# Unread products in TensorE's waits, and the low parts of the first counts moved from GpSimd to VectorE

**Trace summary.** The page is one execution under the profiler, slowest core; times in us unless marked ns, Lnnn a source line. Parts: engine busy times, 40 slices in busy tenths (PEclk is TensorE's granted clock), DMA queues, the critical chain, the costliest instruction groups (busy, mean ns, idle before and its releaser), DMA issues.

```text
span 1004.0 us, 13429 instructions
## 1 busy us (share of the span) xinstructions
PE 829.0 (83%) x4363; PEld 650.7 (65%) x4363; DVE 739.8 (74%) x1474; ACT 489.9 (49%) x889; POOL 363.6 (36%) x243
## 2 busy tenths in 40 slices
PE   2998999988738997699999798899999978566980
PEld 2776785367517886578888576677777766345760
DVE  8898988977985545993327578787787776897548
ACT  3257776445453454224031566566566555553440
POOL 1000000000214553324341466866866666604430
PEclk9999999999867999799999999999999989967995
DMA  5010000082433446332112400200100410472334
GB/s 173 22 34 1 1 1 1 1 293 75 155 111 104 137 148 240 137 117 73 53 43 88 112 1 22 53 11 22 32 1 22 146 44 1 148 261 84 126 119 165
DMA packets 56018, 84.78 MB, mean 84 GB/s; under 512 B 9056, under 2 KB 31840, under 8 KB 55568
## 3 DMA queue, kind: packets, MB, share of 16 engines
q1 hardware_dynamic: 49872, 64.01, 19.6%
q0 software_dynamic: 6080, 19.93, 5.9%
HBM read 57.18 MB, written 22.54 MB: 79 GB/s over the span
## 4 chain that ended last, share of the span: by engine, by line
PE 53%; DVE 34%; issue 5%; ACT 4%; DMA 3%; POOL 1%; DVEq 0%; SPq 0%; POOLq 0%; ACTq 0%
PE PS L340 34%; DVE neg_max L1673 4%; PE PS L2121 3%; PE PS L2136 3%; DVE APL L1049 3%; PE PS L2135 3%; PE PS L2110 3%; DVE late_columns L1240 2%; PE PS L1792 2%; DVE stats L1057 2%; PE PS L1959 2%; DVE early_columns L1240 1%; DMA YT<-expert_rows 1%; DVE XN L1747 1%; DVE stats L1537 1%
## 5 line engine op out<-in xcount | busy, mean ns | idle before, releaser
L670 POOL TENSOR_SCALAR AP__209<-AP__209,rden 128x1024 f32<-128x1024 f32 x64 | 181.9, 2846 | 86.5 <-DVE rden L1678 85.5
L702 ACT ACTIVATE APH<-PS 128x512 fp32r<-128x512 f32 x128 | 72.0, 598 | 70.0 <-PE PS L2121 45.7
L1673 DVE TENSOR_REDUCE neg_max<-PS 128x1 f32<-128x1024 f32 x64 | 78.2, 1222 | 34.8 <-PE PS L2110 33.9
L1049 DVE TENSOR_TENSOR APL<-PS,APH 128x512 fp32r<-128x512 f32 x128 | 83.0, 679 | 23.9 <-ACT APH L702 23.6
L635 POOL MEMSET b<- 72x1024 f32 x1 | 1.0, 952 | 245.5 <-DVE neg_max L1258 245.5
L340 PE MATMUL PS<-XTH,WH 128*128 128x512 f32 x224 | 79.5, 401 | 4.7 <-DVE XTL L1049 3.5
L2121 PE MATMUL PS<-ident,AP__209 128*128 128x128 f32 x512 | 71.5, 281 | 13.0 <-DVE APL L1049 12.3
L2121 PEld LDWEIGHTS PS<-ident,AP__209 128*128 128x128 f32 x512 | 59.3, 143 | 30.0 <-issue 17.3
L340 PE MATMUL PS<-XTL,WH 128*128 128x512 f32 x224 | 77.0, 390 | 0.0
L340 PE MATMUL PS<-XTH,WL 128*128 128x512 f32 x224 | 76.9, 390 | 0.0
L988 ACT ACTIVATE AP__209<-PS,neg_max 128x1024 f32<-128x1024 f32 x64 | 71.4, 1116 | 7.7 <-DVE neg_max L1673 7.0
(11 more groups left out here) (324 smaller groups left out, 2318.7 us busy)
## 6 DMA issues: line engine op xcount, KB each, us to landing
YT<-expert_rows SPq DMA_DIRECT2D x12, 512.0 KB, 7.4
counts<-CT SPq DMA_DIRECT2D x8, 512.0 KB, 4.8
W1R<-in_L_ffn_w SPq DMA_DIRECT2D x8, 512.0 KB, 5.1
W2R<-in_L_ffn_w SPq DMA_DIRECT2D x8, 512.0 KB, 5.2
normalised<-XN SPq DMA_DIRECT2D x2, 2048.0 KB, 7.5
CG<-counts SPq DMA_DIRECT2D x8, 512.0 KB, 3.7
RAW<-in_L_gnn_W SPq DMA_DIRECT2D x16, 256.0 KB, 2.8
W1R<-in_L_ffn_W SPq DMA_DIRECT2D x8, 512.0 KB, 6.9
```

The lines of the kernel that those rows point to most:

```text
L670: gp.tensor_scalar(AP_[:, i % 4, :], AP_[:, i % 4, :], rden[:, i % 4:i % 4 + 1], None, ALU.mult).then_inc(B["norm"], 1)
L702: act.activation(dst, src, Copy, **kw).then_inc(s, 1)
L1049: v.tensor_tensor(dst, src, f(hi), ALU.subtract).then_inc(s, 1)
L1673: v.tensor_reduce(out=neg_max[:, i % 4:i % 4 + 1], in_=banks(2 * (i % 2)), axis=X_AXIS, op=ALU.max, negate=True).then_inc(B["mx"], 1)
```

**Timings so far.**

| stretch, us | what runs there | TensorE busy, us | granted clock | VectorE busy, us |
|---|---|---|---|---|
| 24 to 26 | transposes of the opening | 1.53 of 2 | 0.51 | 1.73 |
| 270 to 272 | transposes ahead of the first gate | 1.45 of 2 | 0.50 | 2.00 |
| 290 to 295 | places of the rows | 0.17 of 5 | 0.50 | 4.66 |
| 311 to 314 | first blocks of the first experts | 3.00 of 3 | 0.50 | 1.12 |
| 400 to 405 | sum of the experts' rows | 0.00 of 5 | 0.50 | 4.83 |
| 410 to 415 | first products of the aggregation | 4.16 of 5 | 0.50 | 4.91 |
| 440 to 445 | the aggregation further on | 5.00 of 5 | 1.00 | 3.69 |
| 888 to 892 | transposes ahead of the second gate | 3.76 of 4 | 0.50 | 3.57 |
| 900 to 905 | places of the rows, second experts | 1.56 of 5 | 0.50 | 4.62 |

**Reference program.**

```python
x = x + gnn0(layernorm(x))        # dense q k^T over 1024 nodes, masked by the adjacency, softmax, @ v
x = x + ffn0(layernorm(x))        # 8 experts, the best two of each node, gelu in between
f = layernorm(x)
neigh = segment_sum(f[src], dst)  # sum over incoming edges
h = relu(((1 + eps) * f + neigh) @ W1 + b1)
x = x + (h @ W2 + b2 + f)
x = x + ffn1(layernorm(x))        # 8-head attention, layernorm, 8 experts, the best one, layernorm
```

**Modification.** GpSimd no longer subtracts the high parts of the first four tiles of counts; VectorE does, between its work on the rows. ScalarE makes the high part of the first rows ahead of that of the second tile of counts. TensorE multiplies a 128x128 matrix of ones by ones (512 columns) a fixed number of times at the places shown, into a bank that nobody reads before it is written anew.

```diff
--- before.py
+++ after.py
@@ -635,9 +635,6 @@
         gp.memset(b2[:, :, :], 0.0).then_inc(M["zeroed"], 1)
         expert_lo(0)
         expert_rows(0)
-        for t in range(4):
-            wait(G["chi"], t + 1)
-            gp.tensor_tensor(CGL[:, t % 2, :], CG[:, t % 2, :], f(CGH[:, t % 2, :]), ALU.subtract).then_inc(G["clo"], 1)
 
 
         with gp.Fori(0, 2) as g:
@@ -927,8 +924,8 @@
 
         root(2, 0, 4)
         counts_hi(0)
+        rows_hi(0)
         counts_hi(1)
-        rows_hi(0)
         rows_hi(1)
         rows_hi(2)
         rows_hi(3)
@@ -1561,16 +1558,20 @@
             rows_of(0)
             rows_of(1)
             rows_lo(0)
+            counts_lo(0)
             rows_of(2)
             rows_lo(1)
+            counts_lo(1)
             rows_of(3)
             rows_lo(2)
             rows_lo(3)
             add_tiles(4, NT, before + 12, counts_between)
+            counts_lo(2)
             norm_root(2, 4, NT)
             for t in range(4, NT):
                 rows_of(t)
                 if t == 5:
+                    counts_lo(3)
                     diagonal(4)
                 if t > 4:
                     rows_lo(t - 1)
@@ -1607,7 +1608,6 @@
 
         for t in range(4):
             row_sum(t)
-        v.wait_ge(G["clo"], 4)
         for t in range(4, NT):
             counts_lo(t)
             if t + 1 < NT:
@@ -1764,9 +1764,18 @@
 
     @block.tensor
     def _(pe):
+        def idle_products(bank, count):
+
+            for _ in range(count):
+                pe.matmul(PS[:, bank, :], ones16[:, :], ones16[:, :].unsqueeze(1).to_broadcast([P, 4, P]), start=True, stop=True)
+
         def transposes(turn, src, ready, before, t0=0, t1=NT):
 
             for t in range(t0, t1):
+                if (turn, t) == (0, 4):
+                    idle_products(7, 5)
+                if turn == 3 and t:
+                    idle_products(6, 13 if t == 4 else 3)
                 pe.wait_ge(ready, before + t + 1)
                 if t >= 4:
                     pe.wait_ge(TR["done"], NT * turn + t - 3)
@@ -1794,6 +1803,7 @@
                                     skip_group_check=n == 1)
             got.then_inc(edges_moved, 1)
 
+        idle_products(7, 46)
         transposes(0, XN0, LN["xn"], 0)
         pe.wait_ge(TR["done"], NT * 1)
         for i in range(2 * KT):
@@ -1901,6 +1911,7 @@
         values(NT // 2 - 1, 1)
 
         def moe(turn, which, ready, before):
+            idle_products((7, 6)[which], (22, 34)[which])
             transposes(turn, XN, ready, before)
             if which == 0:
                 pe.wait_ge(gw_split, 2)
@@ -1922,6 +1933,7 @@
                                    ident[0:2 * NEXP, 0:2 * NEXP])
             got.then_inc(M["gt_ps"], 1)
 
+            idle_products(6, (12, 6)[which])
             pe.wait_ge(M["routed"], routed(which, "picked"))
             for j in range(NT):
                 lhs = ones16 if j else before16
@@ -1937,6 +1949,7 @@
                 got = pe.transpose(PS[0:STACK, 4 + t // 4, (t % 4) * P:(t % 4 + 1) * P],
                                    gates3[:, t, :, :].rearrange("p j c -> p (j c)")[:, 0:STACK], ident[:, :])
             got.then_inc(M["gt_ps"], 1)
+            idle_products(6, (20, 13)[which])
 
             K_, nb, first = CHOICES[which], BLOCKS[which], which * BLOCKS[0]
             lows = sum(2 * NEXP - n for n in POOL_LO[:which])
@@ -1995,7 +2008,9 @@
                                      k == 0, k == HB - 1)
                 got.then_inc(M["y_ps"], 1)
 
+            idle_products(6, (24, 22)[which])
             rows_transposed(0)
+            idle_products(6, 2)
             rows_transposed(1)
             hidden(0)
             def chosen_bias(t):
@@ -2019,6 +2034,8 @@
 
         moe(1, 0, LN["xn"], NT)
 
+        pe.wait_ge(M["acc"], NT)
+        idle_products(4, 56)
 
         for t in range(NT):
             pe.wait_ge(G["lo"], t + 1)
```

**Effect.** New time over old: 1.0033, so close to no change.

The changed kernel took 1012.41 us (median of 20 runs, 1009.39 to 1014.73) against 1008.34 us before (20 runs, 1005.49 to 1011.77): a ratio of 1.0033, 95% interval 1.0021 to 1.0046. It is slower by about 0.3%, outside the range of 997.5 to 1007.0 us. One kernel's runs spread over 5 to 6 us, so the profiled executions (spans 1004.0 and 1010.0 us) are read stage by stage, not by their ends. TensorE's mean granted clock rose from 0.936 to 0.962, and the kernel became slower.

The account below looks back on a forecast made before the run. VectorE and a DMA were taken to pace the routing, with TensorE returning at half clock, and VectorE the stretch before the aggregation; gains of 3.3, 2.5, 0.5 and 2 us took 8.3 off 1010.56, giving 1002.3 us (997.5 to 1007.0).

Parts of the forecast that it names:

- 3.3 us in the first expert stage: First expert stage: eighteen matmuls give back 2.1 us, transposes and hidden layer 1 to 1.5 us; about 3.3 us gained.
- 2.5 us in the last: Last expert stage: VectorE's split would pace the sixteen transposes; with gate products and first block, 2.5 us gained.
- 0.5 us in the opening: Opening: VectorE's splits already follow each other, so only 0.5 us gained.
- should fill the idle stretches: Around the experts' routing: unread products fill TensorE's idle time, so its clock stays at 1.00 instead of returning at 0.50.
- the way to the other side: Unread products overrun their waits at clock 0.50, in the routing and past the aggregation's start: about 1016 us; slower 0.04.
- a clock kept up through the routing gives 6.3 us: Both expert stages and the opening: TensorE's clock staying at 1.00 gains 3.3, 2.5 and 0.5 us.
- the aggregation's mechanism and size: Ahead of the aggregation: GpSimd's four subtractions hold VectorE up; VectorE doing them at 1.15 us each gains about 2 us.
- the fifth tile still waiting: Aggregation: first products start some 3 us earlier, but the fifth tile waits for VectorE, leaving about 2 us gained.

**Why the prediction was wrong.**

The prediction was 1002.3 us: 6.3 us gained by keeping TensorE's clock up (3.3 us in the first expert stage, 2.5 us in the last, 0.5 us in the opening) and 2 us by taking GpSimd's subtractions out of VectorE's way ahead of the aggregation. It took these off 1010.56 us, the median of three runs; over twenty runs the kernel before takes 1008.34 us, so the start was 2.2 us high. The kernel became 4.1 us slower, 1008.34 to 1012.41 us.

**Main cause: the unread products ahead of the gathered rows overrun their wait.** TensorE ran the products and the transposes behind them in program order (products from 301.34 us, transposes from 308.62 us), so a product that is not needed delays a transpose just as one that is. With those products alone taken out of the changed kernel it took 1006.08 us instead of 1012.41; with them alone put into the kernel before it took 1014.66 us instead of 1008.58. Removed and added, they are worth 6 us. Less the 2.3 us that the subtractions gave (below), that comes close to the 4.1 us measured.

**The step that failed first: that the products "should fill the idle stretches".** The whole idle time in a view of waits is not time that can be filled. In the first expert stage the kernel before shows 5.96 us without a matmul ahead of the first gathered rows. In the changed kernel the products begin only after 3.38 us of it, for which the profile names no releaser: the row numbers were ready at 300.09 us and the products began at 301.34 us. In the program, the loads of 23 expert numbers into registers and the wait for the row numbers stand between. Put ahead of both, the products began 0.05 us behind the experts' numbers (298.59 to 298.64 us). A wait alone thus held them hardly at all, and the one for the row numbers had been over for 1.25 us when the products of the changed kernel began (0.78 us in the last stage, 909.59 to 910.37 us). That leaves the register loads as what held them; no run has the wait without the loads. What is left of the idle time is some 2.6 us, and the products took 7.44 us.

**They took that long because the clock had fallen before they began.** The granted clock was 0.50 from 298.8 us on. The gap at the loads is not needed for that: with the products ahead of the loads the clock stood at 0.50 from 298.4 us, and they took 6.89 us. TensorE's weight loads of the changed kernel show the pace:

```profile
304.73 0.15 PEld L1770 LDWEIGHTS PS<-ones 128*128 128x128 f16 x1 [0.28 <-issue]
305.16 0.15 PEld L1770 LDWEIGHTS PS<-ones 128*128 128x128 f16 x1 [0.28 <-issue]
305.58 2.71 PEld L1770 LDWEIGHTS PS<-ones 128*128 128x128 f16 x13 [0.28 <-issue]
```

One product per 0.43 us until 305.58 us, then thirteen in 2.83 us (to the transposes' first load at 308.41 us), 0.22 us each: the low level of 1.2 GHz and then the full 2.4 GHz. The Trainium skill, "TensorE: Matmul & The Clock Gate", section "Wait — 56ns, not 53.3ns?", gives 426.7 and 215.7 ns between starts of 512-column matmuls at the two clocks; this trace agrees. At the full clock throughout, 24 of them would be some 5.2 us by the pace just read, and would still overrun what is left of that idle time.

The prediction named an overrun as the way to the other side, at about 1016 us, and gave a slower kernel 4 chances in 100. It made the overrun hang on the clock alone and did not ask when the fill can start.

**The second step that failed: that a clock kept up through the routing gives 6.3 us.** With the new subtractions and every product except those ahead of the gathered rows the kernel took 1006.08 us, with the subtractions and no product at all 1006.30 us. Four readings of the traces say why.

- The routing itself is not TensorE's. In the first expert stage, from the normalised rows to `lane_of`, VectorE's late step of the places, it took 23.95 us before and 23.95 us after, although the granted clock was 0.50 from 270 to 275 us and from 290 to 295 us before, and 1.00 in both after. Most of that chain is VectorE's and ScalarE's work. In the last stage sixteen transposes took 3.65 us on the path before. After, at a granted clock of 1.00, they ended 3.89 us after they began, as three groups of three unread products stand between them, 0.65 us each. From there the chain runs through ScalarE's copies of the experts' weights (2.95 us from 895.62 us). From the normalised rows to `lane_of` that stage took 26.68 us before and 26.47 us after.
- In the opening nothing was gained: its sixteen transposes took 3.40 us before and 3.51 us after, with the granted clock at 0.51 and 0.57 from 24 to 26 us.
- The eighteen matmuls that took 4.90 us at the low clock took 4.35 us after, and 4.33 us even where the fill started early and the hidden layer ahead of them ran at 1.00: a wait of 1.9 us for the gelu stands between, and the clock fell behind it. Filling one wait did not keep the clock through the next. From the first transposes of gathered rows to the third block the first stage took 18.00 us before and 15.32 us after, 2.7 us less, but those transposes began 4.7 us later; the kernel with no product took 16.68 us there, so not all of the 2.7 us is the products' doing. In the last stage it was 15.38 us before and 15.37 us after.
- Where a fill did fit, in the last expert stage with the products ahead of the loads, it took 22.01 us from `lane_of` to the third block of rows, against 22.52 us before and 22.52 us with no product at all. That is 0.5 us in one profile, and with the 0.2 us above far from 2.5.

**What was right: the aggregation's mechanism and size.** The subtractions moved to VectorE, with ScalarE's new order and no products, gave 2.3 us (1006.30 against 1008.58 us, ratio 0.9976, interval 0.9961 to 0.9990); the forecast was about 2. While GpSimd subtracted, two rows on VectorE took 3.03 us; now a row takes about half a microsecond. GpSimd's subtractions ran beside those rows in the kernel before:

```profile
405.20 5.03 POOL L640 TENSOR_TENSOR CGL<-CG,CGH 128x1024 fp32r<-128x1024 f32 x2 [6.17 <-ACT CGH L702]
```

VectorE's subtraction of 2.75 us began at 408.04 us and ended at 410.79 us, 0.56 us after GpSimd's second one. The Trainium skill, "SBUF — State Buffer", section "🔬 SBUF: two separate sides", says that the port pair which VectorE and GpSimd share is an exclusive lock held for a whole instruction; the trace agrees, with 2.75 us for a subtraction that takes 0.60 us when GpSimd is still. The 56 products ahead of the aggregation add nothing to that: from the experts' rows read back to the split of the attention's input it was 152.65 us with no product and 152.47 us with them, though the first matmuls ran at 0.52 in one and at 1.00 in the other. In both, TensorE's last wait for VectorE is for the third tile's low counts. The forecast had the fifth tile still waiting, so its place was off although its size was right.

In the profiled run of the changed kernel only 1.1 us of this came through: TensorE waited 2.6 us for the third tile's low part, and the clock stood at 0.52 for the two microseconds behind that wait. In the run without the products ahead of the gathered rows a wait of 2.5 us at the same place left it at 1.00. What decides between the two was not tried.

Two more losses between the profiled executions, 1.3 us ahead of the first experts and 0.9 us in the attention, are there in the kernel without any unread product too (2.4 and 1.1 us), so the products don't make them. In the first, two groups of six matmuls around 80 to 84 us took 1.65 and 1.44 us before, at a granted clock of 1.00, and 1.75 and 2.42 us after, at 0.57 to 0.58; with the eight matmuls between them (0.56 and 1.05 us) that is 1.6 us. Why the clock fell there in one profile and not in the other, and what makes the second loss, was not shown.

**What to carry to other kernels.**

Filler work is sized from when the engine can start it, not from when its last real instruction ended: register loads and waits ahead of the fill are idle time that it can't use, and one product too many costs its full length at whatever clock is then granted (0.43 us or 0.22 us here). Before filling for the clock, ask whether the engine sets the end of that stretch, and whether another wait of the same length stands right behind it. Of the parts that were run often enough to tell, only the one that took work out of another engine's way was worth keeping, 2.3 us.

**What the runs showed of the hardware that was not expected.**

TensorE's clock fell after waits of 1.9 us (for the gelu) and of 2.6 us, but not each time: a wait of 2.6 us ahead of the aggregation's third tile was followed by 0.52 in one profile, and one of 2.5 us at the same place by 1.00 in another. The mean granted clock did not tell which kernel is faster: 0.961 and 0.931 went with 1006.08 and 1006.30 us.

Between the experts' numbers and the first product behind the register loads lay 2.95 us with 23 numbers (298.39 to 301.34 us) and 2.19 us with 15 (908.18 to 910.37 us), in which TensorE did nothing. With products queued ahead of them, the same loads left no gap that the profile shows.
